# Two transformer layers on one core: new engine orders and PSUM banks from another search

## The edit

The five engine lists and the string of banks are replaced whole. Each list holds the same steps, in another order where they differ. The order of the small initial loads (`a`), the loads of input batches (`U` to `Z`), the stores of the split queries and keys (`h`) and the loads of their stacks (`i`) on SyncE changes from its start. In the expert stretches the old string names mostly banks 6 and 7, the new one all eight.

In `take_banks`, a layer-1 first product with an odd number took the bank next to that of the even one before it; now it takes one from the string. A layer-0 first product took a bank and its neighbour; now its two banks are named apart. The diff, cut to the first or last rows of three tables and the function:

```diff
@@ -216,54 +216,59 @@
 ORDERS = {
     "pe": (
-        "&ef&efjjjjjjjjjjjjjljjjjjjjjppppppjjlj&jjpepprjjjfpjjrppjrjpjljjrpj&jpjtjrpjprjjpejpjpjrjjprjpjltpjppjjujfpjvpjplrpjprpp&rjpjejjrp"
...
-        "EEEFEFFEEFCFFEECFEFEEFEFFEFEFCCEFEEFEFFECFEFEFEFCFEEEFEFEFFECFEFEFCFEEEFFEEFEFFECFEFCFEEEFFCEFEFEFCEEFEFEFFCEFEFEFEEFFEFEFEFF"),
+        "&ef&efjjjjjjjjjjjj&ljjjjjjjppppjpjpjjpjjlpejjpfjjprjjrprpjjpjjjlrpjtj&pjjrpjprjpjepjjpjrjjprjpljpjptpjjujfjpvpjprplpjrpp&rjpejjjrp"
...
+        "ECEEFFFECEFFFEECFFEEEEEFFFFEFEFECFEEEFFFCCEEFEFFEEFCFEFCEFEFEFEEFFCEEEFFECFEFEFFEEECFFFFEEEFFEECFFECEFFEFEFFCEEEEFFFEFEFEFEFF"
+    ),
...
     "sp": (
-        "aaaaaaaaaaaaaaahhiihhiinUoVWnXohhqinosiqssnohhssniqosZinhqoYhinqoiqnohhnoiiqnoqhhiDnDoiDDBBnBoDDBDDFBDDDDFFDDDBFDFDDFDDFDDFDnhFhFo"
...
+        "UVWhhaaaihhiXaaiinaonsohhsZniossiaaYaqnaohhaaaaainsoinhohinoihqnonhoiinoshhDiqqqqnoqDDDsiBBqssnBDDoDDDDsBFBBDDFFFDDDDDDDFFDDDshFFh"
...
 BANKS = (
...
-    "4206407204602404204270420742042047204620742047204207402764072046204720472042407247062740724024062746024627476767260676764767662667"
-    "6760647672676066476767620676476762760646762767607472767606646762607467672776704672676076767426767076746267670664627670676")
...
+    "7502404602043264721635162247326573252010472513214757130263107472305120365270540301602727254115127013704212702522535741670513241605"
+    "241670530350434270403276312457034527637674362575431450142025374011613427474"
+)
...
@@ -493,12 +498,9 @@
         for s in self.orders["pe"]:
             if s.kind not in RING_OF or (s.kind == "values" and (s.y or s.x % 2)):
                 continue
-            if s.kind == "first" and s.layer and s.x % 2:
-                s.uses = [(self.of("first", 1, s.b, s.x - 1).uses[0][0] + 1, 1)]
-                continue
             bank = int(next(banks))
             if s.kind == "first":
-                s.uses = [(bank + k, 1) for k in range(2 - s.layer)]
+                s.uses = [(bank, 1)] if s.layer else [(bank, 1), (int(next(banks)), 1)]
             else:
```

More of the change, by code:

```diff
@@ L218 @@
     "pe": (
-        "&ef&efjjjjjjjjjjjjjljjjjjjjjppppppjjlj&jjpepprjjjfpjjrppjrjpjljjrpj&jpjtjrpjprjjpejpjpjrjjprjpjltpjppjjujfpjvpjplrpjprpp&rjpjejjrp"
-        "jptjp^pjpwjprjjprppjlrjjprjpjtjfpjju&pjvpepjjrpprpjprjlpprjpjrjtpjrpjp^jpjpjrjpjrpjpwjptpljjupjfjpvpjp&rjprjjprp^jpjrjpjltjpjwpjpr"
-        "ppprjjrrjptplupppvpejjpjfj^jjpwpprrpprzppprppjjp&pjpjtjjjrjlrjejjrjrjjfptjjpupjpjpjlpjvpjjrjpprprjjjCrCEEEEpFtpFECFEFEFFEEEFFEFCEF"
-        "pEFFppECEpFEFjEFEFpCFEEFlEFFE^EpFpFjjFpjrjjrjjprjjprjpptwpjupjlprpjvpjr&jjHpjIjrpjIjpprpjtppjLj^pplNMjrjjrjpwjpjrjjprpj&ptpjHupppv"
@@ L223 @@
[L223 to L226, removed]
@@ L227 @@
-        "vjprpjplrjpj^tjpwpjjrjpj^pjpwjjprppplrrpptpzpupprprpprprppCptpvEpEprprFrErFtFCECEEuEFvFE^FEFFCwEFE^EwFFzFEFEEEFCFEFzCEECEFEFFEFFCF"
-        "EEEFEFFEEFCFFEECFEFEEFEFFEFEFCCEFEEFEFFECFEFEFEFCFEEEFEFEFFECFEFEFCFEEEFFEEFEFFECFEFCFEEEFFCEFEFEFCEEFEFEFFCEFEFEFEEFFEFEFEFF"),
-    "act": (
[L230 to L235, removed]
+        "&ef&efjjjjjjjjjjjj&ljjjjjjjppppjpjpjjpjjlpejjpfjjprjjrprpjjpjjjlrpjtj&pjjrpjprjpjepjjpjrjjprjpljpjptpjjujfjpvpjprplpjrpp&rjpejjjrp"
@@ new lines @@
+        "jppj^tpjpwjprjpjrppjlrjjprjjjtpfjpu&jpjevppjrjpprpjplrjpprpjjrtjjprpjp^jpjpjrjpjrpjpwjptpjjlupjfjppvpr&jpjrjjprp^jpjrjpljtjpjwpjpr"
+        "ppprrjjjrpptlupppvpejpjjjf^jjwpprrpprppzpprpppjj&tpjrpjjejjlrjrjjrjjjftjpjpujpjpjjpvjppjjpljrpjprrjjCrEECEFEFFEFEEFFpECCFEEpFFEF^E"
+        "EFtFCpppFEEEFEpjFFElpFCEEFEFFEEppFFjjjFprjjrjjprjjprpjptwpjujlrppvprjjp&jjHpIpjjrjIpjprpjptLjpj^plpNMjjjrrjjpwpjjrjprp&tpjpHujppvl"
+        "pppIIjjjrrjjLjp^jjpwppjrjpjrpjpMpplNprrjptrjjrjjtj&ujvpHppjjIIjp^wlpppprppzrrLjpprjjppjjppjjpjjMpjptpjjrjj&lrjjjrHjNjrppjpptIuppjv"
@@ new lines @@
+        "ppjCCEEECFCEFEFFEFEFEFEEFEFFljECFIEEFELFFjjEEFFCNpEFEFjjjEEFFEEjFjjFFrpjjrpprlpjp^jjprjpjMjptpjwprpjjrjjr&jjplrppHjtppjjIpjpIpujj&"
+        "jprrppjLvpprjjprjNlpjpHpptrjpMjpjIjjjrjjrr^ltpIjpjL&jjwjHpjujpjjppMppjvpjNpjrjjrpplrjjrjjpIIpjj^Lp&wtpjprjpprjjprpjlpjrjjpMjpjtNpu"
+        "IpjpvpjprpjrjprpjjlrjjHp^pjjIjjpwtppppprrLpjNzpppprrpjppjpjljjprjtjjrjujprjjprjpljjpvppjMjjrjjprpjptpjprpjpjpprpjlpjpjjtjprjujjprj"
+        "pjvrppjlrjpj^tpjpwpjjrj^jjpwpjjprlppprppprpzrppprpprptpprCpuEEpvFFpprEpErrtCrFtFECEu^vEwFFEFECFFzEE^EFFwECEFCFFEEEFFzCEEFEFEEFFFFE"
@@ new lines @@
+        "ECEEFFFECEFFFEECFFEEEEEFFFFEFEFECFEEEFFFCCEEFEFFEEFCFEFCEFEFEFEEFFCEEEFFECFEFEFFEEECFFFFEEEFFEECFFECEFFEFEFFCEEEEFFFEFEFEFEFF"
+    ),
+    "act": (
+        "@d@egfg@defggdlmppppppplpmeppfggppp@lrpmdpppppep@pgrplpppufmpppppgpldppe%mrpppdppp@ppplgprpmfpdugpeppppplpppmrp%ppppdp@pgrpppplpum"
+        "fppppd%pppdgrplpmppppprppluppppep%mfd@ggxpppppppprpppdppelmrppfuppppplpppmCEECEEggFFFFErE%EpFCCFEEFEpFFFEdEEFFpppEEFECFpEEFplFFCEE"
+        "EFFFEmEppFFFppprpppulmppp@pdHp%p#pprppKLpglppmdMKpgp@prpdppuHpplpmpp#%LpdKppppgrpppMlppp@mrKudgpHpp%#dpKlxmppppppgLpprpppp@ppppMld"
+        "mHrppKppugppCCppEEECEFFEFFEEFFEFC#EEEFFFlmCEEE%KELFFFFEEgFpFECFKEFEFFEEEgFFFppplpppmrpdpppMp@dplprmHppp@pppu#dpKppppgLp@rlppmHKppg"
+        "pMp%r#ldppLdmKHpupgpppppMp@#Kplpgrp%mpdLpdppppKppplrpgMppmuppKppgpppl%rHppdmp#pxpKpppgLpppKpprpppplgmpuppprlpmpMppppppppppplprmppp"
+        "up%pplrmpdpp%pdppplxpppmpprpppppppppprCpuEEppppEECr%ECudEExEE%CEdEECEExECEEEECEEEEEECEECEEEEECEEEEECEEECCEEECCEEEECECEEEECECEECCEE"
@@ L238 @@
     "dve": (
[L239 to L242, removed]
@@ L243 @@
-        "Njvj;jIjjjljj:jjjIjwxtyjNzjjljtjjjjjjjjjjljjjvjjjjjjtj00j;0ljjtjjjjjjjjv;jljjjtwjjjj0jwjjxlytzBBvtB;FFtF1BFvF;FFFw1xFywFFFzBFxFyFB"
-        "FzBBFFF2FBFFBFFFFF3FFFBFFBFFFFBFFFEFBFEFFFBEEFFFFEFBFEFFEFFBEFEFFBFEFFBEFFBEFFEFBEFFEFFFEFFEFFEFFEF*F*******//==<<"
+        ",,,effejjjjjjjjjjjjljjjjj,jjjjjjjjljjejjfjj,jjjjljjjjjjtjjjjjejjjjjltjjjjfvjj;,ljjjjjejtjwjjjjjjljjtjfjjjvjje;jjl,jjjjtjjjjjjjwjtj"
+        "ljjjfv;jjjjjjjjljjwtj,jjjtlv;jejjjfjwxjyzjjtjjjjljejjjjjjtjjjfjjjvjjjjjljj;EEEEEEEEEEEEEtEEEjEElEEEEEjjjjjjjjjGjtGjwGGl,jv;jjjj:GI"
@@ new lines @@
+        "jjjGGIjGjtjjl,NjjjjjjjjwtjGGj:vGl;IIjjjjjjjjjGwjjjGG,GGlNjtjjjtjjjv;:jjII,jwxlyzjjjjjjjjjjtjjjljjjjjN:jjtjIvj;EEEEEEEEEEEljIEEEEjj"
+        "EENEEjjjEEEjEjjjjljGjjGjjGjtGj,wGjjjjGjjGlG,jtGjjI:jIjjGjGG,jv;GjjjNjlt:jGGjjGjjjjjI,ltIjjjjjjwjjj:jvjNjjj;ljjjjIIjjwtjjjjjjljjjtj"
+        "Njvj;jjIjljjj:jjjjwIxtyjNzjjjljjjtjjjjjjjjjljvjjjjjj0t0jj;jljjjtjjjjjjv;jljjt00jwjjjjjjjwxlyztBv;FFBB1t1FtFv;wxFFyFFBFzwxFBFBFFFyF"
+        "FBzFFFF2FBFFFFBFFFFFFBBFFFFFFFEFFBB3EFFFEFBFEFFFBBFEFFEEFF**EBFFBFE***FEFFFFEEFF*EFFBFEFFEFFEFFEBBFF*EFFEFF*//==<<"
@@ L245 @@
     ),
     "pool": (
[L247 to L250, removed]
@@ L251 @@
-        "----------------------SS"),
+        "bbbggggmbmpppppgppgbpmpppppppmgppgpbpmbppppppmgpppppgbpppmpbppppgpmbppppgmppppppbbppmppgppgpp44444pp4pm444444p4444pppppmggbppppmpp"
+        "GGGGpGGppbpmGGbbppcGJKpgpmpJbKpppgGGGppGbpbmcppJKpGpGGgppbpppmJKgbbJbcpppmKpppg55p55p55p5p55p5m55p55J55KgbpbmcpJKgppJKgppGGpGGpGGm"
+        "GppbppGGGGpmbppGbpJcGKppbgppGJGKGgmpbpppbcJKpmgppbbJpppcKbgmppppJKpppgJmppKppgpbbmpJppcKgpppJpKpp4444m4ppp4444g44mppp4p44pp44ppp4m"
+        "p44b44pp44b4mp44ppp44p4p4mppp44ppp5p55p55p55pp55p8b858558b8558855688868888866888888688886667888877878888887777888999999999++++++++"
@@ L252 @@
+        "----------------------SS"
+    ),
     "sp": (
-        "aaaaaaaaaaaaaaahhiihhiinUoVWnXohhqinosiqssnohhssniqosZinhqoYhinqoiqnohhnoiiqnoqhhiDnDoiDDBBnBoDDBDDFBDDDDFFDDDBFDFDDFDDFDDFDnhFhFo"
-        "FFissinossnhohsiinoshnohiinoDDDDnoBBBhDDBDhDFDDiFDDBDFDBDFDiDFDFDDDhnDDoFFFFFFhinoinohnhoiiqqqqqnohqqqhnioinhohnioihDDnoDhDDnioino"
-        "nonoBBDBDBDDDDDDDDDDBDDBDBDDBDBDDDDBDQDDDDDDBDBDDDDDDBDDBDDDDBDDDDDBDDDDDDBDDBDDDBDDDBDDDBDDDDDDDRDDRRRRRRR>>>>!!?."),
+        "UVWhhaaaihhiXaaiinaonsohhsZniossiaaYaqnaohhaaaaainsoinhohinoihqnonhoiinoshhDiqqqqnoqDDDsiBBqssnBDDoDDDDsBFBBDDFFFDDDDDDDFFDDDshFFh"
+        "DFinFFoFinonohhiinonohhiinoDDDDnohBBBBDDDDFhFDDiiDDFDFBDDDnsBDDFFFDFDDoDDFFhhFFnioinohhnioniohhniohinohnioihqqnoqqhnioDDiDqqDqqDno"
+        "nonoBBDDBBDBDDDDDBDDDDDBDDDDBBDDDDDDQDDBDDDBDDDDDDDDBBDDDDDBDDBDDBDDRDDDBDDBRDDRRDDDDDDDDBBDDDDDB>DD>DDD>D>RRRR!!?."
+    ),
@@ L256 @@
 }
 BANKS = (
[L258 to L261, removed]
@@ L262 @@
-    "6407676247046247067420647204200472042074260420420472407647024024024207420676420670420674267067426760764720674206727467602746072470"
-    "2640762402760472604204720420402706472064270420642064620470264206476042704240624026402406274706247042740240724676024760762406204204"
-    "0247024026074260402470624702647206420472042072640270642046274062406240427402470246024702467260742042704024062072470247204204204207"
-    "4206407204602404204270420742042047204620742047204207402764072046204720472042407247062740724024062746024627476767260676764767662667"
@@ L266 @@
-    "6760647672676066476767620676476762760646762767607472767606646762607467672776704672676076767426767076746267670664627670676")
```

(11 more changed lines are left out.)

## The computation

```python
x = L0_attn_x                                            # (8, 512, 128)
x = x + _L0_attn_ref(_layernorm(x), wq, wk, wv, wo)      # 4 key/value heads
x = x + _L0_ffn_ref(_layernorm(x), ...)                  # best expert of 8: silu(a) * g @ w2[e], times its probability
x = x + _L1_attn_ref(_layernorm(x), ...)                 # keys/values from a 32-wide latent, rotary positions
x = x + _L1_ffn_ref(_layernorm(x), ...)                  # best 2 of 8: relu(x @ w1[e] + b1[e]) @ w2[e] + b2[e]
return x
```

## Baseline

| what | value |
|---|---|
| median of 3 runs | 964.72 us (964.41 to 970.99) |
| profiled execution | 958.46 us, span 956.7 us |
| TensorE busy | 853.9 us, 89% of the span |
| VectorE busy | 689.7 us, 72% |
| ScalarE busy | 587.9 us, 61% |
| GpSimd busy | 533.0 us, 56% |
| mean granted TensorE clock | 0.972 of full speed |

### Its profile

How to read it: one execution, slowest core, us unless ns; L and a number is a source line. 1 busy time by engine, 2 the same in 40 slices (tenths; PEclk the granted TensorE clock), 3 DMA queues, 4 the chain that set the end, 5 groups by cost and what they waited for, 6 DMA issues and landing times.

```text
span 956.7 us, 24961 instructions
## 1 busy us (share of the span) xinstructions
PE 853.9 (89%) x8968; PEld 571.6 (60%) x8968; DVE 689.7 (72%) x1455; ACT 587.9 (61%) x1097; POOL 533.0 (56%) x809
## 2 busy tenths in 40 slices
PE   3689999989999999888999988999799998899991
PEld 1334455444998445445997544554444687899980
DVE  1889898798545899887557999789999446123437
ACT  3077889865445688675433795879478864453331
POOL 3043544567000688677112886567788785686542
PEclk9999999999999999989999999899899999999996
DMA  5725642445674535433973517434531266787776
GB/s 142 153 79 135 169 115 75 72 115 159 201 220 138 136 124 136 98 118 107 309 232 125 103 48 170 122 103 102 151 85 48 80 194 195 224 232 228 228 231 200
DMA packets 137315, 141.18 MB, mean 148 GB/s; under 512 B 35564, under 2 KB 113452, under 8 KB 137100
## 3 DMA queue, kind: packets, MB, share of 16 engines
q1 hardware_dynamic: 130604, 126.04, 48.0%
q0 software_dynamic: 6592, 13.55, 4.4%
HBM read 98.73 MB, written 44.36 MB: 150 GB/s over the span
## 4 chain that ended last, share of the span: by engine, by line
PE 33%; DVE 10%; issue 3%; SPq 3%; DMA 2%; ACT 2%; POOL 0%; DVEq 0%; ACTq 0%; POOLq 0%
PE psum L1335 10%; PE psum L1345 7%; PE psum L1266 5%; DVE neg_max L1528 4%; PE psum L1222 2%; PE psum L1248 2%; ACT scratch L1457 1%; PE psum L1317 1%; SPq L981 1%; PE psum L1228 1%; PE psum L1292 1%; PE psum L1184 1%; DMA rows_in<-sorted_in 1%; DVE route L1525 1%; SPq L819 1%
## 5 line engine op out<-in xcount | busy, mean ns | idle before, releaser
L1528 DVE TENSOR_REDUCE neg_max<-psum 128x2 f32<-128x768 f32 (+3 forms) x352 | 379.5, 1119 | 40.5 <-PE psum L1228 38.9
L1457 ACT ACTIVATE scratch<-psum 128x1024 f32<-128x1024 f32 x320 | 315.9, 1022 | 79.4 <-PE psum L1248 77.4
L1097 POOL TENSOR_SCALAR_AFFINE_SELECT scratch<-scratch 128x512 f32<-128x512 f32 x256 | 158.5, 641 | 123.2 <-ACT scratch L1457 122.1
L1335 PE MATMUL psum<-rows_t,w_now 128*128 128x128 f32 x1360 | 172.4, 280 | 5.6 <-DMA w_now<-in_w 2.9
L1266 PE MATMUL psum<-scratch,values 128*32 128x512 f32 (+3 forms) x2048 | 167.0, 446 | 1.8 <-POOL scratch L1097 0.8
L1335 PEld LDWEIGHTS psum<-rows_t,w_now 128*128 128x128 f32 x1360 | 160.5, 193 | 13.1 <-issue 10.6
L1222 PE MATMUL psum<-k_stack,q_stack 52*128 52x128 bf16 (+3 forms) x1024 | 132.1, 318 | 17.2 <-DVE neg_max L1528 7.2
L1345 PE MATMUL psum<-w,hidden_t 128*128 x992 | 130.2, 278 | 6.6 <-DVE w L1525 2.7
L1248 PE MATMUL psum<-q_stack,k_stack 55*128 55x512 bf16 (+3 forms) x1024 | 120.2, 308 | 13.5 <-DVE neg_max L1528 7.0
L1345 PEld LDWEIGHTS psum<-w,hidden_t 128*128 128x128 f32 x992 | 118.8, 192 | 11.8 <-issue 11.6
L1494 ACT ACTIVATE hidden_t<-psum,w_now 128x128 f32<-128x128 f32 x236 | 67.0, 370 | 79.4 <-PE psum L1335 57.4
(11 more groups left out here) (142 smaller groups left out, 1026.9 us busy)
## 6 DMA issues: line engine op xcount, KB each, us to landing
w_now<-in_w SPq DMA_DIRECT2D x78, 322.0 KB, 3.7
w_now<-in_w SPq DMA_DIRECT2D x46, 512.0 KB, 5.0
q_stack<-q_parts SPq DMA_DIRECT2D x64, 192.0 KB, 4.1
q_parts<-q_parts SPq DMA_DIRECT2D x16, 384.0 KB, 2.9
k_stack<-k_parts SPq DMA_DIRECT2D x32, 192.0 KB, 3.8
q_parts<-q_parts SPq DMA_DIRECT2D x16, 256.0 KB, 2.9
w<-in_w SPq DMA_DIRECT2D x16, 256.0 KB, 4.4
scratch<-returned SPq DMA_DIRECT2D x16, 256.0 KB, 4.3
```

The costliest lines, as they stand in the source:

```text
L1097: pool.affine_select(out=diag, in_=diag, compare_op=ALU.is_ge, fill=0.0, base=0, pattern=[[0, 4], [1, P]], channel_multiplier=-1).then_inc ...
L1335: ins = pe.matmul(bank[v.bank][:, c * P:(c + 1) * P], w1_now[layer][w.slot][:, n * FFN + c * P:n * FFN + (c + 1) * P], rows)
L1457: act.activation(expd[s.slot], psum[:, u.bank:u.bank + 2, :], ACT.Exp, scale=SCALE).then_inc(read[u.bank], 1)
L1528: return dve.tensor_reduce(out=out, in_=in_, axis=AX, op=op, negate=negate)
```

## Timing with the edit

Slower: a run takes 1.3% more time than it did.

| kernel | median | runs | ratio to the kernel before |
|---|---|---|---|
| before | 964.57 us | 10 | 1 |
| new lists and banks | 979.59 us (973.29 to 982.47) | 10 | 1.0133, 95% interval 1.0101 to 1.0166 |

The change made the kernel slower by 15.0 us by the medians, where 957 us had been forecast. The ratio is that of the means, 978.3 over 965.4 us, and by it the loss is 12.9 us. So the two traces differ by 21.8 us, some 6 us of which are the luck of one execution: its granted clock was 0.972, while 25 executions of the kernel before had 0.961 on average and 12 of the new one 0.963. The mean clock is therefore not what separates the medians.

What follows compares the result with a forecast made beforehand. TensorE was taken to bound the kernel nearly everywhere, so only its idle time could come back: 964.7 - 6 - 1 - 3 + 2 = 956.7 us, near 957, with 941 to 970 us in 8 cases of 10.

Steps and rivals of the forecast that it cites:

- 445 "products" at 112.4 ns: First layer's expert work, 250 to 300 us: TensorE never idle, 445 products in 50.00 us, 112.4 ns each.
- 6 us back in the last expert stage: Last expert stage, 780 to 900 us: a third of the 18.4 us above TensorE's own pace comes back, 6 us.
- 1 us of gain at the start: Start, 12 to 24 us: 1 us of TensorE's 3.6 us idle time comes back.
- 3 us of gain in the attention stretches: Attention stretches: 3 us come back, by estimate; TensorE idles 13.8 us between 530 and 700 us.
- lists without slack for late semaphores: Loss of 2 us: tight lists put TensorE in front of steps that are not ready.
- The 10 us of gains: The gains taken off 964.7 us: 6 us in the last expert stage, 1 at the start, 3 in attention.
- The strongest way to the other side: Attention, 530 to 700 us: late VectorE maxima stop TensorE, doubling 13.8 us idle; nothing gained elsewhere, about 978 us.
- Slower by over 1%: Whole kernel: chance 0.14, against 0.42 for faster by over 1% and 0.44 for within 1%.

## Afterwards

### Why the prediction was wrong

The main cause of the slowdown is that under the new lists TensorE reaches steps before their transfers have landed. TensorE's waits ended by a transfer are 22.7 us in the new kernel and 2.9 us in the old, those ended by ScalarE and VectorE 67 us in both. With the waits for the row maxima and for the experts' first weights taken out of both kernels, every list unchanged, the gap fell from 15.0 us to 4.3 us (by the means of the runs from 12.9 to 4.9 us, give or take 5 us). That the two waits together make most of the loss is shown; the share of each is not, and the remaining 4 to 5 us are open.

- The prediction had TensorE bound the kernel and looked for the outcome in its idle time. That held: its work is the same, and 16.9 us more idle time answer to 15.0 us in the medians. Its unit was misnamed: 445 "products" at 112.4 ns are matmul instructions, two for each float32 product. The sum is not touched, since both sides of it counted instructions.
- It expected 6 us back in the last expert stage from banks and order. Eight banks, put alone into that stage of the old kernel, brought 4.2 us (961.24 us). In the new kernel the stage from its first product to its last took 188.6 us instead of 186.5 us: waits there for weights went from 2.9 to 4.7 us, and what the output evictions gave back was lost in waits for the steps that write the hidden values, so that the waits ended by engines stayed at 8 us. The prediction had named the wait for weights as one that more banks don't shorten, but not as one that a new order could lengthen. It also had the old table name mostly two banks; in the last layer banks 6 and 7 are 99 of the 177 that its expert steps take, and the other six banks are used too.
- It took 1 us of gain at the start, since small loads went behind the loads of input and the stores of queries. TensorE was busy 1.6 us less between 12 and 24 us, and then waited 2.3 us for the first stack of queries; the old kernel has no such wait.
- It took 3 us of gain in the attention stretches. The 170 us looked at show none (156.00 us busy against 156.22 us), and in the traces the two attention stretches between the expert stages grew by 3.8 and 1.4 us.
- The step that failed is the term of 2 us for "lists without slack for late semaphores". The mechanism was named, and it is the main cause; the size was taken without a row. It measured 10.7 us in the two waits that were taken out (8 us by the means). The 10 us of gains that stood against it did not come either, so both parts of the sum were wrong. A row that bears on the term was at hand: in the old kernel the first score of a group begins 2.47 us or more after the issue of its load of maxima ends, in all 32 groups, and TensorE never waits for that load. That doesn't give the size, but it shows a margin of which nothing said that new lists would keep it; in the new kernel the time is 1.6 to 2.4 us in eleven groups, the waits included.
- The largest single loss was in a stage where the prediction saw nothing to lose. It read 50 us of the first expert stage of layer 0 as never idle. In the second one of that layer TensorE was busy 71.2 of 71.4 us in the old kernel; the new SyncE list put eight loads of queries and keys ahead of one slot's weights, TensorE stood for 4.8 us and then worked for 4.3 us at half clock, and the stage took 78.9 us. With one of these stack steps (four loads) moved behind three weight loads, it took 74.1 us.
- The strongest way to the other side was set on VectorE's maxima in attention, doubling idle time there, with 978 us. The time was nearly right by luck, the reason wasn't: waits ended by VectorE fell from 36.1 to 27.8 us. Slower by over 1% had been given a chance of 0.14.

Moving six of the late scores one step back gained nothing (982.14 us), since the idle time came back behind VectorE and ScalarE. So the loss may be not TensorE's standing still as such but the late start of the scores, which delays the engines behind them; that reading fits the runs but was not isolated.

The Trainium skill, "DMA: Bandwidth & Descriptors", section "Rules for kernel authors", advises to issue a transfer early and to wait on its semaphore late. The traces agree: with 2.47 us or more between the maxima's load and its use TensorE never waited for maxima; in the new kernel, with at most 2.4 us in eleven groups, it waited 7.3 us for them in all. The same page, section "Latency and other measured facts", says that an access to HBM takes 0.2 us on average and 2 us at high load; no run here shows HBM's part by itself, only whole transfers, of which one weight load took 10.03 us where the median is 4.5 us.

### What to carry to other kernels

A new order can use up slack that the old one had between a load and its use; ask of each transfer how much later than its median it can land before a busy engine stops, and keep that margin for loads behind a burst in the same queue. When a change mixes several parts, time each alone: here eight banks in the last stage were worth 4.2 us alone, and the whole change lost 15.0 us. A wait that is only moved to another engine returns nothing; take it out in a test kernel, in both versions, and see what the difference between them does.

### What the runs showed of the hardware

The same kernel's time goes with the clock that TensorE is granted. Over the 25 executions of the kernel before in one series the mean granted clock lay between 0.953 and 0.969 and the time between 960.37 us (0.968) and 972.78 us (0.953). The spread of 12 us is nearly as large as the effect of the change, so two profiled executions can't be compared without it.

A 4.8 us stop of TensorE, waiting for the weights of slot 10, cost more than itself: the clock went from 2.4 to 1.2 GHz 2.4 us before the products resumed and stayed there 4.3 us into them, and sixteen matmul instructions took 3.78 us instead of 1.8 us.
